# Bias slices of GpSimd asked for later, a low-rank product moved ahead of the key, and the first two routed tiles woven into the last shared units

## The diff under test

There are four edits. ScalarE's copy of an expert's first merged product no longer waits until GpSimd has cut the group before it: it waits for the sum alone, which GpSimd now writes to another buffer. On tiles without a first merge, TensorE does `low_rank` ahead of the key and query projections. VectorE works out the row numbers of the gathers one pair of shared units earlier. And the first two routed tiles begin between the last shared products, where before they began after all of them.

```diff
                 pool.wait_ge(merge_sb, 3 * g + 2)
-                nc.gpsimd.tensor_tensor(l_ps[:, 0:n], l_ps[:, 0:n], l_be1[:, 0:n], ALU.add).then_inc(l_sum, 1)
+                if not isinstance(g, int) or g > 0:
+                    pool.wait_ge(l_cut, 4 * g)
+                nc.gpsimd.tensor_tensor(l_rest[:, 0:n], l_ps[:, 0:n], l_be1[:, 0:n], ALU.add).then_inc(l_sum, 1)
...
             pool.wait_ge(r_done, 1)
-            pool.wait_ge(sh_ps, 2 * (TOK // U))
+            pool.wait_ge(shx_ok, TOK // U)
...
-            def merge_copy(n, j, at_col, cut_before=None):
+            def merge_copy(n, j, at_col, summed=None):
                 act.wait_ge(merge_ps, n + 1)
-                if cut_before is not None:
-                    act.wait_ge(l_cut, cut_before)
+                if summed is not None:
+                    act.wait_ge(l_sum, summed)
...
-                            cut_before=4 * e + 4 if j == 0 else None)
+                            summed=e + 1 if j == 0 else None)
...
-            for u in range(TOK // U - 2, TOK // U):
-                shared_gelu(u)
...
+            shared_gelu(TOK // U - 2)
             act.wait_ge(r_done, 1)
-            act.wait_ge(sh_ps, 2 * (TOK // U))
+            act.wait_ge(shx_ok, TOK // U)
+            for t in range(2):
+                widen(t, t, 16)
             for t in range(2):
                 copy_first(act, copy, t, t, 0)
-            for t in range(2):
-                widen(t, t, 16)
+            shared_gelu(TOK // U - 1)
             routed_tiles(0)
...
+            row_numbers()
             tile_experts()
             shared_two(2 + BATCHES // 4)
-            row_numbers()
-            shared_two(TOK // U // 2 - 1, last=True)
+            sh_multiply(TOK // U - 1, 1)
...
                 dve.wait_ge(g_ok, 2 * t + (hf + 1))
+                if isinstance(t, int) and t < 2 and hf == 0:
+                    dve.wait_ge(shy_ps, NT - 2 + 2 * t)
...
+                    if first and s == 0:
+                        for v in range(2):
+                            combine(TOK // U - 1, v, 1)
...
             dve.wait_ge(r_done, 1)
-            dve.wait_ge(sh_ps, 2 * (TOK // U))
+            dve.wait_ge(shx_ok, TOK // U)
+            rowT_copy(0, 0)
             for t in range(2):
                 copy_first(dve, V.tensor_copy, t, t, 1)
-            rowT_copy(0, 0)
+            for v in range(2):
+                combine(TOK // U - 2, v, 0)
...
                 if merge_a:
                     merge(*merge_a, rows=i - 2 if late else None)
+                elif late:
+                    low_rank(i - 2, merged)
                 if one_more:
                     project_k(i + 1)
                     project_q(i + 1)
-                if late:
+                if merge_a:
                     low_rank(i - 2, merged)
...
-            shared_next(TOK // U - 2, 0)
-            shared_out(TOK // U - 1, 1)
+            for hf in range(2):
+                hidden(TOK // U - 1, 1, hf)
...
+            rows_transpose(0, 0)
+            shared_out(TOK // U - 2, 0)
+            first_layer(0, 0)
+            rows_transpose(1, 1)
+            shared_out(TOK // U - 1, 1)
             pe.wait_ge(d_w2, 16 * NE)
             pe.wait_ge(r_done, 1)
-            pe.wait_ge(comb_ok, NT)
-            rows_transpose(0, 0)
-            first_layer(0, 0)
-            rows_transpose(1, 1)
             routed_tiles(0)
```

More of the change, by code:

```diff
@@ L406, in cut_bias @@
                 pool.wait_ge(merge_sb, 3 * g + 2)
-                nc.gpsimd.tensor_tensor(l_ps[:, 0:n], l_ps[:, 0:n], l_be1[:, 0:n], ALU.add).then_inc(l_sum, 1)
+                if not isinstance(g, int) or g > 0:
+                    pool.wait_ge(l_cut, 4 * g)
+                nc.gpsimd.tensor_tensor(l_rest[:, 0:n], l_ps[:, 0:n], l_be1[:, 0:n], ALU.add).then_inc(l_sum, 1)
                 pool.wait_ge(l_sum, g + 1)
-                nc.gpsimd.tensor_tensor(l_high[:, 0:n], l_ps[:, 0:n], col["past_high"].to_broadcast([P, n]),
+                nc.gpsimd.tensor_tensor(l_high[:, 0:n], l_rest[:, 0:n], col["past_high"].to_broadcast([P, n]),
                                         ALU.mult).then_inc(l_cut, 1)
                 pool.wait_ge(l_cut, 4 * g + 1)
-                nc.gpsimd.tensor_tensor(l_rest[:, 0:n], l_ps[:, 0:n], l_high[:, 0:n], ALU.subtract).then_inc(l_cut, 1)
+                nc.gpsimd.tensor_tensor(l_rest[:, 0:n], l_rest[:, 0:n], l_high[:, 0:n], ALU.subtract).then_inc(l_cut, 1)
                 pool.wait_ge(l_cut, 4 * g + 2)
@@ L1386, in first_layer @@
                     pe.wait_ge(act_ok, 2 * t)
+                else:
+                    pe.wait_ge(sha_ok, 2 * (TOK // U))
                 pe.wait_ge(w1bx_ok, t + 1)
@@ L1405, in second_layer @@
                     pe.wait_ge(act_ok, 2 * t + (hf + 1))
-                    if hf == 0 and not (isinstance(t, int) and t < 2):
+                    if hf == 0 and isinstance(t, int) and t < 2:
+                        pe.wait_ge(comb_ok, NT)
+                    elif hf == 0:
                         pe.wait_ge(y_ok, t - 1)
```

## What the kernel has to compute

```python
x = x + attn(cond(x, itok_B_0_15, cond_weight, cond_bias), ...)   # 64 sequences of 64 tokens, 256 wide, 16 heads, ALiBi
x = x + ffn(cond2(x, itok_B_0_3, lora_A, lora_B, lang_embed), ...)

def cond2(x, ids, A, B, emb):                    # rank 16, 4 languages
    t = einsum('bsd,brd->bsr', x, A[ids])
    return einsum('bsr,bdr->bsd', t, B[ids]) + emb[ids][:, None, :]

def ffn(x, ...):                                 # 12 experts, hidden 768, top 2; shared hidden 512
    ys = geglu(xf @ Ws1 + bs1) @ Ws2 + bs2       # geglu: a * gelu(g)
    top_val, top_idx = top_k((xf @ Wr + br) / 1.5, 2)
    w = one_hot(top_idx) weighted by softmax(top_val)
    h = einsum('nd,edh->enh', xf, We1) + be1
    yE = einsum('enh,ehd->end', geglu(h), We2) + be2
    return ys + einsum('end,ne->nd', yE, w)
```

## Where the time went without the edit

| what | value |
|---|---|
| median of 3 runs | 883.92 us (883.76 to 885.71) |
| profiled execution, its own time | 885.9 us |
| its span | 884.0 us |
| mean granted TensorE clock | 0.986 |
| TensorE matmul busy | 828.5 us, 94% of the span |
| VectorE busy | 543.3 us, 61% |
| GpSimd busy | 402.7 us, 46% |
| ScalarE busy | 294.2 us, 33% |
| TensorE on the chain that ended last | 76% |
| GpSimd on it | 8% |

### One profiled run, no edit

How to read it: one execution, slowest core, us unless ns; L and a number is a source line. 1 busy time by engine, 2 the same in 40 slices (tenths; PEclk the granted TensorE clock), 3 DMA queues, 4 the chain that set the end, 5 groups by cost and what they waited for, 6 DMA issues and landing times.

```text
span 884.0 us, 28455 instructions
## 1 busy us (share of the span) xinstructions
PE 828.5 (94%) x9821; PEld 689.5 (78%) x9822; DVE 543.3 (61%) x1231; ACT 294.2 (33%) x783; POOL 402.7 (46%) x511
## 2 busy tenths in 40 slices
PE   6899999999999999979999799999999999999995
PEld 5777777777777778856777588888888888888884
DVE  3675565556555556758887356666666666666662
ACT  0233323333333333334323223343333333333330
POOL 2133343334334444210100357676777676767662
PEclk7999999999999999999999899999999999999998
DMA  8445555454454443104862313232323232323222
GB/s 274 139 118 153 163 163 161 143 147 147 151 159 134 140 149 106 46 1 138 250 231 71 118 25 37 35 37 32 36 33 37 32 37 32 37 31 37 32 35 24
DMA packets 49004, 85.60 MB, mean 97 GB/s; under 512 B 7266, under 2 KB 27554, under 8 KB 48834
## 3 DMA queue, kind: packets, MB, share of 16 engines
q1 hardware_dynamic: 33634, 68.76, 25.2%
q0 software_dynamic: 13888, 15.13, 13.2%
q10 hardware_dynamic: 1440, 1.16, 0.5%
HBM read 68.48 MB, written 16.55 MB: 96 GB/s over the span
## 4 chain that ended last, share of the span: by engine, by line
PE 76%; POOL 8%; issue 6%; DVE 5%; ACT 2%; ACTq 1%; DMA 1%; POOLq 1%; another core or an unknown queue 0%; DVEq 0%
PE ps L1409 22%; PE ps L1397 13%; PE ps L1310 6%; PE ps L1113 5%; PE ps L1392 4%; PE ps L1188 3%; PE ps L1299 3%; PE ps L1132 3%; PE ps L1380 2%; PE ps L1160 2%; PE ps L1172 2%; PE ps L1203 2%; PE ps L1100 2%; PE ps L1219 1%; POOL be_bc L407 1%
## 5 line engine op out<-in xcount | busy, mean ns | idle before, releaser
L1409 PE MATMUL ps<-arena,stage 128*128 x900 | 206.6, 379 | 0.0
L1409 PEld LDWEIGHTS ps<-arena,stage 128*128 128x128 f32 x900 | 165.2, 190 | 19.5
L476 POOL DMA_INDIRECT out_dram<-stage,to_row x75 | 120.6, 1608 | 89.8 <-DVE stage L1030 85.2
L634 ACT ACTIVATE stage<-ps 128x384 f32<-128x384 f32 x150 | 71.3, 490 | 232.6 <-PE ps L1397 229.8
L1397 PE MATMUL ps<-token_rows,token_rows_T 64*128 64x128 f32 x1800 | 144.6, 289 | 0.0
L1397 PEld LDWEIGHTS ps<-token_rows,token_rows_T 64*128 64x128 f32 x1800 | 120.7, 191 | 0.0
L468 POOL DMA_INDIRECT token_rows<-gated_rows,from_row x75 | 75.1, 1001 | 76.6 <-DVE to_row L918 54.0
L1008 DVE COPY token_rows<-ps 128x128 f32<-128x128 f32 x75 | 21.9, 291 | 131.1 <-PE ps L1381 131.1
L386 POOL TENSOR_TENSOR arena<-arena 128x256 f32<-128x256 f32 x32 | 23.3, 728 | 172.6 <-DVE arena L759 172.5
L1015 DVE TENSOR_TENSOR stage<-ps,stage 128x384 f32<-128x384 f32 x150 | 75.9, 546 | 2.0 <-ACT stage L634 2.0
L1113 PE MATMUL ps<-arena 128*128 128x128 f32 x512 | 67.4, 286 | 5.5 <-ACT arena L529 5.5
(11 more groups left out here) (170 smaller groups left out, 1482.6 us busy)
## 6 DMA issues: line engine op xcount, KB each, us to landing
stage<-in_we_dram SPq DMA_DIRECT2D x36, 512.0 KB, 4.3
arena<-in_cond_w_dram SPq DMA_DIRECT2D x64, 256.0 KB, 2.9
arena<-in_we_dram SPq DMA_DIRECT2D x12, 768.0 KB, 4.8
arena<-in_x_both_dram SPq DMA_DIRECT2D x32, 256.0 KB, 2.6
arena<-in_L_cond_bias_dram SPq DMA_DIRECT2D x64, 64.0 KB, 2.8
out_dram<-arena SPq DMA_DIRECT2D x32, 128.0 KB, 1.7
be_bc<-in_be_rows_dram SPq DMA_DIRECT2D x13, 192.0 KB, 2.8
gated_rows<-token_rows POOLq DMA_DIRECT2D x2, 1152.0 KB, 10.3
```

Of the source, the lines that this page charges most:

```text
L476: pool.indirect_dma_start(out_rows, bass.IndirectOffsetOnAxis(to_row[:, t:t + 1], 0), y_sb[t % YR], None, compute_op=ALU.add).then_inc(d_a ...
L634: nc.scalar.activation(g_sb[hf], ps[:, 2 + hf, 0:HH], ACT.Gelu).then_inc(g_ok, 1)
L1409: last = mm(ps[:, 4 + s % 2, 0:D], actT_sb[s % 2][:, hf, j * P:(j + 1) * P], arena[:, ds(e * E2 + (NJ * hf + j) * D, D)], start=(hf == 0 a ...
```

## On the chip

The kernel now needs 3.0% less time.

The changed kernel takes 857.75 us (median of 4 runs, 856.82 to 859.0) where the kernel before took 883.84 us beside it: a ratio of 0.9698, 95% interval 0.9681 to 0.9715, or 26.7 us less (25.2 to 28.2); the two medians are 26.1 us apart. The profiled execution took 856.82 us, its span is 854.9 us, and its mean granted TensorE clock 0.993.

A forecast was written before the change was run, and what follows sets the result against it. TensorE was taken to bound both places where the change acts, so only waits in which it stands still count. 14.3 + 3.5 + 5.5 = 23.3 us off 883.9 us gave 860.6 us, range 856 to 867.

The forecast's parts named there:

- The copy that waited for GpSimd's last slice: Attention loop: a copy asking for the sum alone ends the low-rank product's wait in 12 passes; whole 14.3 us counted.
- The low-rank product ahead of the key: Tiles without a first merge: it fills the key projection's wait for the transposed input's copy; 3.5 of 4.1 us counted.
- the product's wait for the copy before it: Tiles without a first merge: may show now and then, so 3.5 us was counted of the 4.1 us lost.
- The seam: Between the stages: earlier gathers and two last shared products fill three stand-stills, 6.3 us together; 5.5 us counted.
- a new wait that never came: Between the stages: one short new wait allowed for, so 5.5 us was counted of 6.3 us.
- The early gathers: Between the stages: with row numbers worked out some 12 us earlier, the gathers are there in time.
- The way in which it would have ended slower: Every tile: low-rank product waits for ScalarE's copy, delaying the key by more than the waits removed; about 890 us, slower 0.02.

## Afterwards

### Why the prediction was right, and which of its terms were mis-sized

The main cause of the 26 us is that TensorE, which bounds the kernel, no longer stands still in two places: in the attention stage, where asking for GpSimd's sum and not for its last slice took 15.5 us off the loop and the low-rank product ahead of the key 2.2 us off it and 1.1 us off the tiles behind it, and at the seam between the shared and the routed stage, where the earlier row numbers and the woven order together took off 10.1 us of the profiled execution and 8.6 us of a usual one. That makes 27.4 us with the usual seam, against 26.1 us between the two medians, 883.84 and 857.75 us, and 26.7 us (25.2 to 28.2) by the ratio. The granted clock differs between executions by as much as the rest: in the profiled execution of the kernel after it fell to 0.50 between the attention and the shared stage, which cost 1.1 us, and in that of the kernel before it did not. How often it falls there is not shown. The forecast was 860.6 us, with 23.3 us in three terms; the measured time lay inside its range of 856 to 867 us, and two of the three terms, the copy's and the seam's, were too small by more than a microsecond, and the low-rank product's came out near its size by two errors that cancel.

**The copy that waited for GpSimd's last slice: 14.3 us forecast, 15.5 us measured.** The mechanism held. TensorE's low-rank product waited for ScalarE's copy, and that copy for the last of four cuts, 3.9 us after the sum that it could have waited for. With that edit alone the kernel took 870.06 us where it had taken 885.22 us, and the wait of the low-rank product was gone from the trace. The term was read from the waits, 1.2 us of idle time in each of 12 passes, and that understates the stand-still. From the start of the key projection to the start of the low-rank product it was 3.32 us before and 1.89 us with the edit, 1.43 us less, since the end of the matmul before it is modelled and reaches into the gap; and the product's four matmuls, begun from rest, took 0.54 us to the next line's start instead of 0.43. Of these 1.54 us some 0.1 us per pass came back: over ten passes the mean pass went from 23.90 us to 22.48 us. The Trainium skill, "TensorE: Matmul & The Clock Gate", section "Step-by-step: what each phase is for", says that the last column still has to pass through the array after it has entered. The trace agrees, as far as its modelled ends go: small matmuls put into the gaps of the seam start 56 ns apart (40 in 2.24 us), while the record of each is 219 ns long.

**The low-rank product ahead of the key: 3.5 us forecast, 3.3 us measured, 2.2 us in the loop and 1.1 us behind it.** The size is right and in part by luck, as two errors cancel. The gap, 0.24 us as idle time, is 0.40 us by the starts around it (0.62 us from the line ahead of it to the key projection, where the next line otherwise follows after 0.22 us), and 0.44 us with what the matmuls begun from rest behind it lose; and something took over half of that back in the loop, which the forecast did not have. It named the product's wait for the copy before it as what might take something back. That wait did not come. What came was a wait for the exponentials: in these tiles the chain from the scores through VectorE's maximum and subtraction to ScalarE's exponential is about as long as TensorE's work meanwhile. In the kernel before, the exponential ended at 216.65 us and the transposes that need it began at 216.91 us. In the kernel after there is nothing between:

```profile
204.41 1.06 ACT L542 ACTIVATE arena<-arena 128x1024 f32<-128x1024 f32 x1 [1.65 <-DVE arena L736]
```

It ends at 205.47 us, and TensorE's transposes start at 205.52 us. So 0.44 us were gained in such a tile of the loop and 0.27 us given back, 0.22 us as the wait, too short to show as idle time, and 0.05 us in the transposes begun from rest. In the four tiles behind the loop the edit kept 0.27 us each, 1.1 us in all (40.71 us where it was 41.77 from the loop's end to the last transposes of probabilities). The totals hide this: from the last merge product to the last shared hidden layer both kernels take 146.9 us, since the clock fell to 0.50 in the profiled execution of the kernel after and the next stretch took 5.34 us where it had taken 4.23. VectorE's maximum and subtraction and ScalarE's exponential together are 16% of the chain that ended last in the loop of the kernel after (its shares by line, 42.7 to 322.6 us; in the kernel before, 16.3% of that chain was issue, GpSimd's cuts stood in it, and these three are not in the part of its list that the view shows):

```profile
by line: PE ps L1229 11.4%; PE ps L1142 9.4%; PE ps L1170 8.9%; PE ps L1123 8.5%; PE ps L1182 8.3%; PE ps L1110 8.0%; PE ps L1233 7.3%; DVE arena L732 5.7%; DVE arena L736 5.7%; ACT arena L542 4.9%; PE ps L1162 4.2%; PE ps L1198 3.8%; PE ps
```

**The seam: 5.5 us forecast, 10.1 us in the profiled execution and about 8.6 us usually.** The forecast took the three idle times, 6.3 us, and nothing of what they did to the work between them, and took 0.8 us off for a new wait that never came. This is the term that was mis-sized most. In the kernel before, TensorE stood still twice with 0.4 us of work between, and its granted clock fell to 0.50, which is 1.2 GHz. The first layer of tile 0 then took 3.63 us instead of 1.94 us, that of tile 1 3.44 us, and the clock was back at 1.00 only 10 us after it had fallen. With small matmuls put into the gaps of the kernel before, and nothing else changed, the clock stayed at 1.00 and the first layer took 1.94 us, which shows the cause. The Trainium skill, in the same page's section "What's actually happening", says that a gate lets only a part of the pulses of a 2.4 GHz clock through, depending on how busy TensorE has been; by that rule the idle times at the seam are paid for again behind them, and the trace agrees, at 1.7 and 1.5 us in the two first layers.

The idle times themselves were read too long, which hid part of the error. Of the 2.32 us ahead of the first transpose, 1.6 us was a late start of one VectorE operation that occurred in that one execution; in two other kernels with the same seam the gap was 0.72 us and the seam 21.0 us long. A usual seam thus has 0.72 + 2.05 + 1.95 = 4.7 us of idle time, which by starts is 5.1 us of standing still (0.8, 2.2 and 2.1 us), and 3.5 us of slow clock: 1.7 and 1.6 us in the two first layers, and 0.25 us in the transposes between them, from whose start to the first layer of tile 1 it is 2.63 us at the slow clock and 2.38 us with the gaps filled. The early gathers came as forecast, 12 us sooner.

**The way in which it would have ended slower** was that the low-rank product, close behind the second and third merge products, waits for their copies at every tile. With the low-rank product moved and nothing else changed, no such wait is in the trace, and the kernel took 881.83 us where it had taken 885.22 us.

### What to carry to other kernels

Where TensorE bounds, measure a wait by the distance between the starts on both sides of it, not by the idle time alone, and look at the granted clock of the work behind it: at this seam 5.1 us of standing still, 4.7 us of it shown as idle time, cost another 3.5 us. Compare two stretches only where their clocks agree: here a fall of the clock in one execution hid a gain of 1.1 us. Where an engine asks for the end of a chain of operations, see which of its steps frees the buffer; here four of five lay between, and another buffer for the first result was worth 15.5 us. Before a gap is filled by moving work forward, see what the next wait behind it depends on: here over half of what was gained in a tile of the loop came back at once, as a wait for exponentials whose chain had been hidden by 0.26 us.

### What was not expected of the hardware

Two stand-stills with 0.4 us of work between them, 0.72 and 2.05 us in the usual execution, came before TensorE's granted clock fell to 0.50, in all three executions traced with that seam and empty gaps, and 30 to 40 matmuls of 128 columns in each gap, into a spare bank and of no use otherwise, held it at 1.00. Ahead of the shared stage all but the same work and the same stand-still of 1.75 us were followed by a fall of the clock in four executions of the six profiled and not in the other two. Among 16 executions of the kernel before, the three with a mean granted clock of 0.980 took 887.9 to 888.8 us and the three with 0.988 to 0.990 took 883.1 to 883.8 us; where the clock fell in those is not shown. One VectorE operation started 1.6 us after the usual moment with no releaser in the profile, in one execution of the six profiled; what held it is open.
